# Attention scores from four 32-row tiles in plain fp32, with a new order of steps and PSUM banks

### What is the reference?

```python
def _L1_gnn_ref(h, adj, Wq, bq, Wk, bk, Wv, bv, Wo, bo):   # 8 heads of 32
    q = split_heads(h @ Wq.T + bq)
    k = split_heads(h @ Wk.T + bk)
    v = split_heads(h @ Wv.T + bv)
    scale = 1.0 / np.sqrt(D_HEAD)
    scores = jnp.einsum('bhqd,bhkd->bhqk', q, k) * scale
    mask = (adj == 0)[None, None, :, :]
    scores = jnp.where(mask, -jnp.inf, scores)
    attn = jax.nn.softmax(scores, axis=-1)
    out = jnp.einsum('bhqk,bhkd->bhqd', attn, v)
    out = out.transpose(0, 2, 1, 3).reshape(b, n, D_MODEL)
    return out @ Wo.T + bo
...
x = _layernorm(x + _L0_gnn_ref(x, adj, L0_gnn_W, L0_gnn_b), axis=-1)
x = _layernorm(x + _L1_gnn_ref(x, adj, ...), axis=-1)
x = _layernorm(x + _L2_gnn_ref(x, adj, L2_gnn_W, L2_gnn_a_src, L2_gnn_a_dst), axis=-1)
x = _layernorm(x + _L3_gnn_ref(x, adj, ...), axis=-1)
```

### Which lines change?

Q and K are kept whole in fp32 (`q_sb`, `k_sb`, two buffers each). The scores of four heads are issued together: head a has its 32 features on partitions 32a to 32a+31 and its own PSUM bank. The splits of q and k, the stacks and their transfers are gone. Transposed rows have one PSUM bank for all heads. ScalarE copies q, VectorE copies k. The reciprocals' spreading, the low part of o and the final normalization of layers 1 and 3 go from VectorE to GpSimd. The steps of all engines are in a new order. In the layers beside attention only buffer names change. In the diff, "..." also stands for removed lines, which are seen in the kernel above.

```diff
...
-        q_parts = sb("q_parts", [P, 2, DT, N], F32R)
-        k_mixed = [sb(f"k_mixed{i}", [P, 2, DT, N], F32R) for i in range(2)]
-        k_low_sb = sb("k_low_sb", [P, DT, N], F32R)
-        qz = [sb(f"qz{i}", [P, HG, 2, DT, N], F32R) for i in range(2)]
+        xt_odd = sb("xt_odd", [P, 2, DT, N], F32R)
+        mj_high = sb("mj_high", [P, 2, DT, N], F32R)
+        mj_low = sb("mj_low", [P, 2, DT, N], F32R)
+        q_sb = sb("q_sb", [P, 2, DT, N])
+        k_sb = sb("k_sb", [P, 2, DT, N])
...
-        BANK_X, BANK_O, BANK_PROJ, BANK_S, BANK_PT = 0, 1, 2, 4, 6
+        BANK_X, BANK_O, BANK_PROJ, BANK_PT, BANK_S = 0, 1, 2, 3, 4
...
+            def pool_normalize(self, pool, g):
+                pool.wait_ge(self.s["rstd_ready"], g.count(1, 1))
+                wait(pool, self.stored[g.par], g.turns(16))
+                part(pool)
                 for nt in range(NT):
...
+                    last = nc.gpsimd.tensor_scalar(y_out[:, g.par, nt * D:(nt + 1) * D], self.y(g)[:, nt, :],
...
+                def recip_rows(g):
+                    pool.wait_ge(S["recip_ready"], g.count(1, 1))
+                    wait(pool, S["recip_t_ps"], g.count())
                     part(pool)
...
+                    r = recip[:].rearrange("p (h q) -> p h q", q=NT)
+                    for qt in range(NT):
+                        last = nc.gpsimd.tensor_scalar(recip_rep[:, qt].rearrange("p (h d) -> p h d", h=H),
+                                                       r[:, :, qt:qt + 1].to_broadcast([P, H, DH]),
+                                                       defined[:, qt:qt + 1], 1.0, ALU.mult, ALU.mult)
+                    last.then_inc(S["recip_rep_ready"], 1)
+
+                def o_low(g):
+                    pool.wait_ge(S["o_high"], g.count(1, 1))
+                    part(pool)
+                    nc.gpsimd.tensor_tensor(o_parts[LOW][:].rearrange("p t n -> p (t n)"),
+                                            o_t[:].rearrange("p t n -> p (t n)"),
+                                            o_parts[HIGH][:].bitcast(F32).rearrange("p t n -> p (t n)"),
+                                            ALU.subtract).then_inc(S["o_low"], 1)
+
+                def step(g):
+                    if g.has(-1):
+                        recip_rows(g + -1)
                     if g.has(1):
                         self.pool_residual(pool, g + 1, [bias_o[self.L][:]] * NT)
...
+                    if g.has(-1):
+                        o_low(g + -1)
                     if g.has(-2):
                         self.pool_rstd(pool, g + -2)
+                        self.pool_normalize(pool, g + -2)
                 return step
 
             def tensor(self, pe):
                 S = self.s
                 W = {n: wt[(self.L, n)] for n in "qkvo"}
 
...
+                def project_t(w, bank, ot):
+
+                    return three_pass(ps[:, bank, ot * N:(ot + 1) * N],
+                                      [([w[p][:, kt, ot * P:(ot + 1) * P] for p in (0, 1)],
+                                        [xt[p][:, kt, :] for p in (0, 1)]) for kt in range(DT)])
 
...
                 def q(g):
                     pe.wait_ge(S["xt_high"], g.count(1, 1))
                     pe.wait_ge(S["xt_low"], g.count(1, 1))
...
+                    project_t(W["q"], BANK_X, 0)
+                    project_t(W["q"], BANK_X, 1).then_inc(S["q_ps"], 1)
+
+                def k(g, ot):
+                    if ot == 0:
+                        wait(pe, S["y_summed"], g.count(1, -2))
+                    last = project_t(W["k"], BANK_PROJ, ot)
+                    if ot == DT - 1:
+                        last.then_inc(S["k_ps"], 1)
+
+                def v(g):
+                    pe.wait_ge(S["k_ready"], g.count(1, 1))
+                    for nt in range(NT):
+                        last = three_pass(ps[:, BANK_PROJ, nt * D:(nt + 1) * D],
+                                          [([xt[p][:, kt, nt * P:(nt + 1) * P] for p in (0, 1)],
+                                            [W["v"][p][:, kt, :] for p in (0, 1)]) for kt in range(DT)])
+                    last.then_inc(S["v_ps"], 1)
+
+                def scores(g, ot):
+
+                    if ot == 0:
+                        pe.wait_ge(S["q_ready"], g.count(1, 1))
+                        pe.wait_ge(S["k_ready"], g.count(1, 1))
+                    wait(pe, S["max_ready"], g.count(H, ot * HG))
                     for qt in range(NT):
...
+                        for a in range(HG):
+                            head = slice(a * DH, (a + 1) * DH)
+                            last = nc.tensor.matmul(ps[:, BANK_S + a, qt * N:(qt + 1) * N],
+                                                    q_sb[head, g.par, ot, qt * P:(qt + 1) * P],
+                                                    k_sb[head, g.par, ot, :], start=True, stop=True)
                     last.then_inc(S["scores_ps"], 1)
 
                 def transpose_probs(g, h):
                     pe.wait_ge(S["exp_ready"], g.count(H, h + 1))
...
+                    if h % 2:
+                        pe.wait_ge(S["pt_even"], g.count(H // 2, (h + 1) // 2))
+                    else:
+                        wait(pe, S["pt_odd"], g.count(H // 2, h // 2))
                     for kt in range(NT):
                         for qt in range(NT):
                             last = nc.tensor.transpose(
...
+                                ps[:, BANK_PT, kt * N + qt * P:kt * N + (qt + 1) * P],
...
                 def transpose_recip(g):
 
                     pe.wait_ge(S["recip_rep_ready"], g.count(1, 1))
...
                     if g.has(2):
...
+                        pe.wait_ge(S["q_ready"], g.count(1, 3))
                     for ot in range(DT):
                         for qt in range(NT):
                             last = nc.tensor.transpose(
...
                                 recip_rep[:, qt, ot * P:(ot + 1) * P], ident[:])
                     last.then_inc(S["recip_t_ps"], 1)
 
...
+                def project_out(g, nt):
+                    if nt == 0:
+                        pe.wait_ge(S["o_high"], g.count(1, 1))
+                        pe.wait_ge(S["o_low"], g.count(1, 1))
+                        if g.has(2):
+                            pe.wait_ge(S["v_ready"], g.count(1, 3))
+                        else:
+                            pe.wait_ge(S["y_summed"], g.count())
+                    last = three_pass(ps[:, BANK_PROJ, nt * D:(nt + 1) * D],
+                                      [([o_parts[p][:, ot, nt * P:(nt + 1) * P] for p in (0, 1)],
+                                        [W["o"][p][:, ot, :] for p in (0, 1)]) for ot in range(DT)])
+                    if nt == NT - 1:
+                        last.then_inc(S["y_ps"], 1)
+
+                def step(g):
+                    now, after, before = g.has(0), g.has(1), g.has(-1)
+                    if now:
+                        scores(g, 0)
+                    if before:
+                        transpose_probs(g + -1, 7)
+                    if after:
+                        q(g + 1)
+                    if before:
+                        pv(g + -1, 1)
+                    if now:
+                        transpose_probs(g, 0)
+                    if before:
+                        transpose_recip(g + -1)
+                    if after:
+                        k(g + 1, 0)
+                    if now:
+                        transpose_probs(g, 1)
+                    if after:
+                        k(g + 1, 1)
+                    if now:
+                        transpose_probs(g, 2)
+                        scores(g, 1)
+                        transpose_probs(g, 3)
+                    if after:
+                        v(g + 1)
+                    if now:
+                        pv(g, 0)
+                        transpose_probs(g, 4)
                     if g.has(2):
...
+                        if after:
+                            pe.wait_ge(S["q_ready"], g.count(1, 2))
+                        if before:
+                            pe.wait_ge(S["recip_t_ready"], g.count())
+                        self.pe_transpose_x(pe, g + 2)
+                    if before:
+                        project_out(g + -1, 0)
+                    if now:
+                        transpose_probs(g, 5)
+                    if before:
+                        project_out(g + -1, 1)
+                    if now:
+                        transpose_probs(g, 6)
                 return step
 
...
+                def q_copy(g):
+                    act.wait_ge(S["q_ps"], g.count(1, 1))
+                    wait(act, S["scores_ps"], g.count(2, -2))
                     for ot in range(DT):
...
+                        last = nc.scalar.activation(q_sb[:, g.par, ot, :], ps[:, BANK_X, ot * N:(ot + 1) * N],
+                                                    ACT.Identity, bias=bias_q[self.L][:, ot:ot + 1])
+                    last.then_inc(S["q_ready"], 1)
 
```

(174 more changed lines are left out.)

50 lines of the change are left out of this document (3 added, 47 removed).

### What does the profiler show before the change?

How to read it: one execution, slowest core, us unless ns; L and a number is a source line. 1 busy time by engine, 2 the same in 40 slices (tenths; PEclk the granted TensorE clock), 3 DMA queues, 4 the chain that set the end, 5 groups by cost and what they waited for, 6 DMA issues and landing times.

```text
span 1467.1 us, 40955 instructions
## 1 busy us (share of the span) xinstructions
PE 1380.2 (94%) x11768; PEld 1246.7 (85%) x11768; DVE 1237.5 (84%) x4289; ACT 1098.5 (75%) x3315; POOL 332.4 (23%) x658
## 2 busy tenths in 40 slices
PE   5999979999999999999689998799999999999996
PEld 4888878989899898989588887689888898989985
DVE  6888758888988899888768887589888988898887
ACT  3444468888888888888567775688888888888885
POOL 5555511111211111111012223111112111121110
PEclk9999989999999999999989999899999999999999
DMA  4333343334333343333112222433334333433331
GB/s 140 108 113 111 101 99 87 102 88 100 98 88 100 92 101 93 93 93 93 51 73 100 101 100 79 106 90 95 95 96 99 90 100 88 101 97 87 99 89 49
DMA packets 87601, 138.87 MB, mean 95 GB/s; under 512 B 18289, under 2 KB 38385, under 8 KB 87537
## 3 DMA queue, kind: packets, MB, share of 16 engines
q1 hardware_dynamic: 87536, 138.09, 34.8%
HBM read 12.20 MB, written 8.39 MB: 14 GB/s over the span
## 4 chain that ended last, share of the span: by engine, by line
PE 81%; DVE 8%; issue 5%; ACT 2%; DMA 1%; SPq 1%; DVEq 1%; POOL 1%; POOLq 0%; ACTq 0%
PE ps L237 34%; PE ps L733 16%; PE ps L743 16%; PE ps L758 9%; PE ps L403 3%; PE ps L772 2%; DVE stats L434 1%; DVE probs L1137 1%; DVE probs_t L1192 1%; DVE probs_t L1146 1%; PE ps L1063 1%; ACT probs L846 1%; DMA x_res<-y_out 0%; DMA x_in<-x_res 0%; DVE mean_var L442 0%
## 5 line engine op out<-in xcount | busy, mean ns | idle before, releaser
L846 ACT ACTIVATE probs<-probs,neg_max 128x256 f32<-128x256 f32 x1024 | 510.3, 502 | 59.2 <-DVE neg_max L924 55.9
L924 DVE CUSTOM_DVE_ANT_0 probs<-ps,mask 128x256 f32<-128x256 f32 x1024 | 391.0, 419 | 73.2 <-PE ps L733 68.9
L733 PE MATMUL ps<-k_mixed,qz 128*128 128x256 f32 x2048 | 347.5, 292 | 19.2 <-DMA x_res<-y_out 17.8
L743 PE MATMUL ps<-ident,probs 128*128 128x128 f32 x2048 | 315.2, 276 | 2.4 <-ACT probs L846 2.2
L733 PEld LDWEIGHTS ps<-k_mixed,qz 128*128 128x128 f32 x2048 | 281.1, 192 | 20.6 <-DMA x_res<-y_out 18.2
L743 PEld LDWEIGHTS ps<-ident,probs 128*128 128x128 f32 x2048 | 231.1, 140 | 57.9 <-issue 51.0
L854 ACT ACTIVATE probs_t<-ps 128x512 f32<-128x512 f32 x256 | 152.0, 594 | 121.9 <-PE ps L743 121.9
L932 DVE COPY probs_t<-ps 128x512 f32<-128x512 f32 x256 | 176.3, 688 | 42.2 <-PE ps L743 39.3
L846 ACT ACTIVATION_READ_ACCUMULATOR probs<-probs,neg_max 128x1 f32 x1024 | 196.0, 191 | 0.0
L682 POOL CAST k_mixed<-k_mixed 128x512 fp32r<-128x512 f32 x64 | 39.1, 611 | 651.0 <-ACT k_mixed L822 651.0
L758 PE MATMUL ps<-probs_t,v_sb 128*32 128x256 f32 x2048 | 137.0, 384 | 16.2 <-issue 11.2
(11 more groups left out here) (185 smaller groups left out, 3486.2 us busy)
## 6 DMA issues: line engine op xcount, KB each, us to landing
qz<-q_parts SPq DMA_DIRECT2D x256, 128.0 KB, 2.4
x_res<-y_out SPq DMA_DIRECT2D x96, 256.0 KB, 2.3
x_in<-x_res SPq DMA_DIRECT2D x96, 256.0 KB, 2.3
qz<-q_parts SPq DMA_DIRECT2D x256, 64.0 KB, 2.0
k_mixed<-k_low_sb SPq DMA_DIRECT2D x256, 64.0 KB, 2.0
x_in<-in_x SPq DMA_DIRECT2D x32, 256.0 KB, 2.8
out_y<-y_out SPq DMA_DIRECT2D x32, 256.0 KB, 2.2
x_res<-in_L_gnn_W SPq DMA_DIRECT2D x3, 256.0 KB, 4.8
```

The costliest lines, as they stand in the source:

```text
L733: last = nc.tensor.matmul(ps[:, BANK_S + h % 2, qt * N:(qt + 1) * N], qz[g.par][:, a, i, ot, qt * P:(qt + 1) * P], k_mixed[g.par][:, a % 2 ...
L743: last = nc.tensor.transpose(ps[:, BANK_PT + h % 2, kt * N + qt * P:kt * N + (qt + 1) * P], probs[:, h % 4, qt, kt * P:(kt + 1) * P], iden ...
L846: last = nc.scalar.activation(probs[:, h % 4, qt, :], probs[:, h % 4, qt, :], ACT.Exp, bias=neg_max[:, g.par, j:j + 1], scale=-1.0, accum_ ...
L924: last = nc.vector.tensor_tensor_reduce(probs[:, h % 4, qt, :], ps[:, BANK_S + h % 2, qt * N:(qt + 1) * N], mask[:, qt, :], -SCALE, HIGHES ...
```

### How fast was the old version?

| | |
|---|---|
| time, median of 3 runs | 1468.41 us (1467.74 to 1468.66) |
| span of the profiled execution | 1467.1 us |
| TensorE matmul busy | 1380.2 us, 94% |
| VectorE busy | 1237.5 us, 84% |
| ScalarE busy | 1098.5 us, 75% |
| GpSimd busy | 332.4 us, 23% |

### What was predicted before the run?

A ScalarE-TensorE loop over one transpose bank bounds the step: 13.0 - 0.6 + 2 x 2.3 = 17.0 us, plus 0.3, so 17.3 to 17.5; 64 x 0.9 = 58 us more, preparation slightly less: 1520 us, range 1450 to 1600.

### Faster or slower?

The kernel now needs 6.1% more time.

The changed kernel takes 1558.49 us (median of 4 runs, 1557.19 to 1560.10); the kernel before took 1468.54 us beside it. The ratio is 1.0614, 95% interval 1.0599 to 1.0629: 90 us slower. The profiled execution's span is 1557.0 us.

The account below looks back on a forecast made before the run.

Parts of the forecast that it names:

- a ring over the single transpose bank: Steady attention step: twice, ScalarE waits for transpose, score group, transpose before its next copy; loop 17.0 us a step.
- The saving on TensorE: Attention step: score matmuls fall from 3.8 us to about 2 x 1.05 us; TensorE alone then needs 14.7 us.
- ScalarE's own work: Attention step: ScalarE loses the K copy, 0.8 us of 13.85, and keeps about 13.0 us.
- The gaps: ScalarE's two waits a step: 2.3 us each, with the 0.63 us copy of o_t done in one of them.
- The wait for head 4's maximum behind the statistics: Attention step: exponential 4 waits for its maximum behind VectorE's statistics, adding some 0.3 us to the loop.
- The preparation without the zeroed buffers: Preparation: without zeroed buffers it gives back a few us.
- The rival, TensorE at 14.7 us setting the step: Attention steps: ScalarE's gaps are smaller than read, 64 x 1.8 = 115 us go, about 1355 us; faster 0.23.

### Why the prediction of slower was right, and its size too small

**What was forecast.** 1520 us, range 1450 to 1600, slower with a chance of 0.75. Measured: 1558.49 us against 1468.54, 90 us slower where 52 was forecast. The forecast was that ScalarE and TensorE wait for each other in a ring over the single transpose bank, twice a step: copy of a head, transpose, score group, transpose, copy. Right: the direction, and this ring at the end of the step. In the middle of the step the chain goes instead from transpose 2 over VectorE's copy of head 2, the statistics and the maximum of head 4. The forecast had this path only as an addition of 0.3 us; it is 0.41, so the sum hardly suffers.

**Main cause.** The transposed probabilities had two PSUM banks and are left with one, since four heads' scores at once occupy four of eight. With one bank, transpose and copy of successive heads can't overlap: each transpose waits for the copy of the head before, each copy stands in the in-order queue of ScalarE or VectorE, and TensorE's work waits behind the transpose. What this costs depends on where the copies stand in those queues. The single bank put alone into the kernel before cost 130 us (1598.8 us). In the changed kernel, with its one bank kept and only the copies of heads 1 and 5 put ahead of the exponentials of heads 3 and 7, 66 of the 90 us went (1492.1 us). So the loss is made by bank and order together, and the prices of the two don't add. That the lighter score matmuls, the work taken from VectorE and the new order are what makes 90 us out of 130 is likely but not shown; the changed kernel was not run with two transpose banks.

The Trainium skill ("TensorEngine Tiling (Array Packing)", Restrictions and Gotchas) says that row tiling increases PSUM pressure, because different row tiles write to different banks and may not use one at the same time. This case agrees on the pressure: scores went from two banks to four, the transposed probabilities from two to one, and the projections from two to one. That row tiles can't share a bank no run here shows.

**The projections' bank.** This second loss is not in the forecast. TensorE waits 0.41 us a step for ScalarE's copy of q before it may transpose the reciprocals in the same bank, and 0.28 us for the copy of v before the output projection (6.9 and 4.8 us in 17 steps). Neither wait is on the chain of the two steps from 423 to 459 us; no run gave this bank back.

**What the order of the calls costs.** ScalarE does copy 5, then waits 2.47 us (every second step 2.72) while TensorE does transpose 6, a score group of 1.08 us and transpose 7; after copy 1 it waits 1.95 us beside a 0.63 us copy. The move of copies 1 and 5 just told lets exponentials run while TensorE goes on, with the same work on the same engines. Taking the score group out from between transposes 6 and 7 gave nothing (1566.5 us, gap 2.45 us), since VectorE's 0.69 us copy and its hand-offs then fill nearly the same time. Computing the groups twice added 82 us, although TensorE is idle 12% of the time.

**The saving on TensorE: right for the scores, too large in sum, and worth nothing here.** The forecast was that sixteen instructions on 32-row tiles would take about 1.05 us, as the sixteen on column tiles do. They take 1.08 us, so scores fell from 3.8 to 2.2 us a step. But TensorE, forecast to need 14.7 us a step in all, is busy 15.7 us of 17.79, only 0.6 us less than the 16.3 before. The same transposes show 0.60 to 0.63 us behind a wait or a score group where most took 0.44 us in the unbroken stream before. And in the kernel before with the single transpose bank alone, the same matmuls were busy 17.0 us a step instead of 16.3. TensorE's busy share fell from 99% to 88%, and the difference became waiting.

**The terms that were too small.** The step was forecast at 17.3 to 17.5 us; it is 17.79 (17.65 and 17.92 in turn), 1.26 us over the 16.53 before and not 0.9. ScalarE's own work was right: forecast 13.0 us a step, measured 12.9. The gaps were put at 2.3 us, the middle one less the 0.6 us copy; they are 2.47 and 2.72, and 1.95 in the middle. The wait for head 4's maximum behind the statistics was put at 0.3 us and is 0.41. A run with the statistics moved behind head 6's maximum priced it at 28.5 us (1529.9 us), but with the copies of heads 1 and 5 moved as well the statistics' place is worth only 7 us. 64 x 1.26 = 81 us. The preparation without the zeroed buffers gave nothing back: the first score group of layer 1 starts at 192.87 us, before at 191.44.

The last 9 us lie outside the steady steps. Before, the last step of layer 3, without the next graph's projections, shrank to 13.7 us between the first weighted sums of its last two graphs (1433.70 to 1447.42); after, the ring held it at 15.8 (1516.01 to 1531.78). And from the last weighted sum to the end of the kernel it took 13.0 us before and 17.5 us after. There the final normalization on GpSimd is on the chain; the residual sum of the last graph waits for that of the graph before:

```profile
1546.02 2.43 POOL y_out L458 x2
```

These are two tiles of 1.2 us; VectorE took 0.41 us for one. The rest of the 9 us was not followed up.

**The rival, TensorE at 14.7 us setting the step (1355 us), fell.** It needed gaps smaller than read, and they were larger. With copies 1 and 5 and the statistics all moved, the kernel takes 1485.1 us and the step 16.6 us, of which TensorE is busy 15.7. So 14.7 us was out of reach for this design in any order that was run.

**GpSimd's new work was not the main cause.** Its three new operations are slower there: the normalization takes 1217 ns a tile where VectorE took 409, the low part of o 1272 ns where it took 692, the spreading of the reciprocals 475 ns where it took 350. But in steady steps the transposes and score groups wait for none of them; they wait for the copies of ScalarE and VectorE. Behind the last weighted sum the normalization is on the chain, and that stretch grew by 4.5 us in all. Moving the work back alone was not tried.

**What stays open.** With copies 1 and 5 and the statistics moved, the kernel (1485.1 us) still exceeds the kernel before by 16.5 us. These are not divided between the one transpose bank, the projections' bank, the order that is left (VectorE's copy of head 4 still waits behind maxima and statistics) and the layers' ends. A kernel with 32-row scores and two transpose banks, which would show what the lighter scores are worth, was not tried; all eight banks are in use, so another would have to be given up.

### What carries over to other kernels?

Count PSUM banks before counting matmul time: a change that runs four products at once takes four banks, and the buffer that it pushes out may be what kept two engines apart. Where one buffer passes between engines with in-order queues, write down the ring (transpose, hand-off, copy, hand-off) with everything that stands between in each queue; here its sum, and not any engine's busy share, set the step. Then look for independent work that can stand in the gap: swapping two pairs of calls on one engine was worth 66 us here.

### What did the runs show of the hardware that was not expected?

A second score group directly behind the first costs 0.86 us for 16 instructions, 54 ns each, while the first alone takes 1.08 to 1.15 us: 0.2 to 0.3 us belong to the start of a group. The Trainium skill ("TensorEngine Tiling (Array Packing)", Key Properties) says that changing the tiling mode drains TensorE; this would fit that, but the runs don't tell a drain from another start cost.

VectorE did not suffer from a busier GpSimd: the masked maximum took 420 ns with GpSimd busy 38% of the span and 419 ns with 23%. GpSimd's own one-input normalization took three times as long as VectorE's (1217 against 409 ns).

The busy time of the same matmuls is not fixed. With waits between them, made by the single transpose bank in the kernel before, the records of 400 to 600 us show 17.0 us a step where 16.3 were shown in the nearly unbroken stream. The ends of matmuls are modelled in these records, so part of this may be the profile's; but a sum of TensorE's work taken from an unbroken stream comes out too low for a broken one.
